# A four-layer modulated convolution stack with FFN: x without its zero column, no second filler, another order of steps

## What was changed

x is stored for the kernel without the zero column at its head, and lands in a buffer with 15 unused columns and a zero column ahead of it, which VectorE now clears itself; the rows that are sent are 512 floats (2048 bytes) where they were 513. The second call of the filler, `keep_busy(4)`, is taken out. `conv_h0(0)` stands ahead of `demod()`. The lists of ScalarE, VectorE and TensorE have another order; apart from the filler they hold the same steps. The lists are cut here after the first third; further down, steps also move by a few places, and the last steps stay (FFN of pair 3).

```diff
@@ -48,6 +48,7 @@
     SB = S // P
     N = S // 2
     XW = S + 1
+    XPAD = 15
     OD = 3 * (N + 1)
     HW = OD + N + 2
     GW = 2 * 3 * (N + 2)
@@ -105,7 +106,7 @@
         stage = sb("stage", [P, 3, CH // 2 * 3 * P])
 
 
-        X = sb("X", [P, 2, 2, XW])
+        X = sb("X", [P, 2, 2, XPAD + XW])
         XS = sb("XS", [P, 2, 2, XW], F32R)
         H = sb("H", [P, 2, HW])
         R32 = sb("R32", [P, 2, 12 * C])
@@ -236,7 +237,7 @@
             return qrB[C:P, 4 * C * a:4 * C * a + 3 * C].rearrange("p (t c) -> p t c", c=C)
 
         def x_cols(i, a):
-            return X[:, i % 2, a, :]
+            return X[:, i % 2, a, XPAD:]
 
         def h_raw_cols(i, a):
 
@@ -279,7 +280,7 @@
         @block.sync
         def _(sp):
             def load_x(i):
-                sp.dma_start(X[:, i % 2, :, :], x_pairs[i - 1]).then_inc(x_landed[i % 2], 16)
+                sp.dma_start(X[:, i % 2, :, XPAD + 1:], x_pairs[i - 1]).then_inc(x_landed[i % 2], 16)
 
             def load_ffn(r, half):
                 sp.dma_start(ffn_raw(r, CH // 2 * half, CH // 2 * (half + 1)),
@@ -293,11 +294,11 @@
 
             sp.dma_start(mod[:], mods).then_inc(l_mod, 16)
             sp.dma_start(stat32[:, H_TAB:Q_TAB, :], conv_tabs[:, 0:4, :]).then_inc(l_htab, 16)
-            sp.dma_start(x_cols(0, 0), x_first[0]).then_inc(x0_landed[0], 16)
+            sp.dma_start(x_cols(0, 0)[:, 1:], x_first[0]).then_inc(x0_landed[0], 16)
             sp.dma_start(conv_w[:], conv_sq).then_inc(l_sq, 16)
             sp.wait_ge(dve_zeros, 1)
             load_taps(1, 4, 3, l_w3)
-            sp.dma_start(x_cols(0, 1), x_first[1]).then_inc(x0_landed[1], 16)
+            sp.dma_start(x_cols(0, 1)[:, 1:], x_first[1]).then_inc(x0_landed[1], 16)
             load_taps(0, 3, 4, l_w1)
             sp.dma_start(w_edge[:], conv_edge).then_inc(l_ends, 16)
             sp.dma_start(x_edge[:].rearrange("c t b -> c (t b)"), x_ends).then_inc(l_ends, 16)
@@ -466,6 +467,7 @@
 
             def split_x(i, a):
                 act.wait_ge(x_landed[i % 2], 16 * ((i + 1) // 2))
+                act.wait_ge(dve_zeros, 1)
                 act.wait_ge(s0_ready, 1)
                 if i > 1:
                     act.wait_ge(h_psum, upto(i - 1, a))
@@ -550,94 +552,94 @@
                 act.wait_ge(l_lora, 16)
                 nc.scalar.activation(BT[:], lb_raw, ACT.Copy).then_inc(bt_hi, 1)
 
+            h_table0(0)
             h_table_hi()
+            h_table0(1)
             square_weights()
-            h_table0(0)
             root()
-            h_table0(1)
             t_scale0(0)
-            h_from_psum(0, 0)
             t_scale0(1)
             edge_taps()
+            h_from_psum(0, 0)
             qr_table_hi()
-            split_x(1, 0)
+            h_columns(0, 0)
             q_scale0(0)
             q_scale0(1)
+            scale_t(1, 0)
+            split_x(1, 0)
             h_from_psum(0, 1)
+            scale_t(1, 1)
+            h_columns(0, 1)
+            r_from_psum(0, 0)
             ffn_hi(0, 0)
-            scale_t(1, 0)
-            h_columns(0, 0)
-            r_from_psum(0, 0)
+            r_from_psum(0, 1)
+            h_from_psum(1, 0)
             ffn_hi(0, 1)
-            split_x(1, 1)
-            h_columns(0, 1)
-            h_from_psum(1, 0)
-            r_from_psum(0, 1)
-            scale_t(1, 1)
-            y_from_psum(0, 0)
-            ffn_hi(1, 0)
-            h_columns(1, 0)
-            scale_t(2, 0)
             q_split(1, 0)
...
@@ -649,6 +651,7 @@
                 return t.unsqueeze(1).broadcast_to([t.shape[0], n, B])
 
             nc.vector.memset(warm[:], 1.0).then_inc(warm_ready, 1)
+            nc.vector.memset(X[:, :, :, XPAD:XPAD + 1], 0.0)
             nc.vector.memset(taps[:], 0.0).then_inc(dve_zeros, 1)
             for t in (s_sq[:], R32[0:C, :, 7 * C:8 * C], R32[C:P, :, 0:C], R0[0:C, :, 7 * C:8 * C],
                       R0[C:P, :, 0:C], stat32[:, R_TAB:R_TAB + 1, :], stat32[:, BLOCKS - 1:BLOCKS, :]):
@@ -920,125 +923,125 @@
                 dve.wait_ge(ye_scaled, 1)
                 nc.vector.tensor_scalar(y_fix[:], y_fix[:], conv_b[:, 3:4], None, ALU.add).then_inc(edges_ready, 1)
 
+            first_scale()
             all_scales()
-            first_scale()
+            later_scales()
+            edge_biases()
+            h_table_lo()
             square_scales()
             sum_weights()
             t_tap_sums()
             variance()
-            later_scales()
+            t_taps()
             demod_roots()
             scale_e2()
             scale_e3()
-            t_taps()
+            r_tap_sums()
             scale_b0()
-            h_table_lo()
-            r_tap_sums()
-            edge_biases()
+            scale_e1()
+            edge_h()
+            edge_h_columns()
             r_taps()
-            edge_h()
-            scale_e1()
             edge_h_scale()
             qr_table_lo()
-            edge_h_columns()
             edge_u_scale()
             edge_u_bias()
+            scale_t(1, 0)
+            edge_u_outermost()
             split_x(1, 0)
-            edge_u_outermost()
-            ffn_lo(0, 0)
             r_odd_from_psum(0, 0)
             edge_v_scale()
             edge_v_bias()
+            scale_t(1, 1)
+            r_odd_from_psum(0, 1)
             h_differences(0, 0)
             r_sums(0, 0)
-            scale_t(1, 0)
-            split_x(1, 1)
             edge_y_scale()
+            ffn_lo(0, 0)
+            h_differences(0, 1)
             edge_y_bias()
-            r_odd_from_psum(0, 1)
-            scale_t(1, 1)
-            h_differences(0, 1)
-            y_from_psum(0, 0)
             r_sums(0, 1)
-            h_differences(1, 0)
-            ffn_lo(0, 2)
             q_split(1, 0)
...
@@ -1108,6 +1111,7 @@
             def conv_h0(a):
 
                 pe.wait_ge(x0_landed[a], 16)
+                pe.wait_ge(dve_zeros, 1)
                 pe.wait_ge(h_tab0_ready, a + 1)
                 even, odd, next_even = x_cols(0, a)[:, 0:N], x_cols(0, a)[:, N + 1:XW], x_cols(0, a)[:, 1:N + 1]
                 for half, xs in ((0, (even, odd)), (N, (odd, next_even))):
@@ -1249,102 +1253,101 @@
             first_modulation()
             modulations()
             keep_busy(6)
+            conv_h0(0)
             demod()
-            conv_h0(0)
             conv_h0(1)
             edge_h()
             make_q0()
-            keep_busy(4)
             edge_u()
             make_r0()
             edge_v()
             conv_h(1, 0)
             edge_y()
+            make_q(1)
             conv_y0(0)
-            make_q(1)
+            make_r(1)
+            conv_y0(1)
             turn_y(0, 0)
-            conv_y0(1)
-            make_r(1)
+            make_q(2)
+            conv_h(1, 1)
+            conv_y(1, 0)
             turn_y(0, 1)
-            conv_h(1, 1)
-            make_q(2)
+            conv_h(2, 0)
+            make_r(2)
             ffn(0, 0, 0, 6)
             ffn(0, 0, 6, 12)
             ffn(0, 0, 12, 18)
             ffn(0, 0, 18, 24)
-            conv_y(1, 0)
             ffn(0, 1, 0, 6)
-            make_r(2)
             ffn(0, 1, 6, 12)
+            turn_y(1, 0)
             ffn(0, 1, 12, 18)
-            conv_h(2, 0)
             ffn(0, 1, 18, 24)
-            turn_y(1, 0)
+            ffn(0, 2, 0, 6)
             conv_y(1, 1)
+            ffn(0, 2, 6, 12)
+            turn_z(0)
             make_q(3)
-            ffn(0, 2, 0, 6)
-            ffn(0, 2, 6, 12)
+            turn_y(1, 1)
             conv_h(2, 1)
             ffn(0, 2, 12, 18)
-            make_r(3)
...
@@ -1402,7 +1405,7 @@
         pairs[:, :, :, :, 2:] = x[own].reshape(B // 2, 2, C, T).transpose(0, 2, 1, 3)[:, None]
         pairs = pairs.reshape(B // 2, 2, C, 2, T // 2 + 1, 2)
         pairs = np.stack([pairs[:, e, :, :, :, e] for e in range(2)], axis=1).reshape(B // 2, P, 2, -1)
-        pairs = np.concatenate([pairs[..., 0::2], pairs[..., 1::2]], axis=3)
+        pairs = np.concatenate([pairs[..., 0::2], pairs[..., 1::2]], axis=3)[..., 1:]
         arrays = {"x": x[own], "x_first": pairs[0].transpose(1, 0, 2), "x_pairs": pairs[1:], "x_ends": ends, "mods": np.concatenate([cond[own].T] + columns + [mod_cols], axis=1)} | shared
         maps.append({name: np.ascontiguousarray(a) for name, a in arrays.items()})
 
```

More of the change, by code:

```diff
@@ L576, in _ @@
-            scale_t(1, 1)
-            y_from_psum(0, 0)
-            ffn_hi(1, 0)
-            h_columns(1, 0)
-            scale_t(2, 0)
             q_split(1, 0)
             q_split(1, 1)
-            yt_out(0, 0)
+            h_columns(1, 0)
+            split_x(1, 1)
+            y_from_psum(0, 0)
+            scale_t(2, 0)
+            scale_t(2, 1)
             h_split(1, 0)
-            scale_t(2, 1)
-            y_from_psum(0, 1)
             r_from_psum(1, 0)
             r_from_psum(1, 1)
-            yt_out(0, 1)
+            y_from_psum(0, 1)
@@ L590, in _ @@
             r_split(1, 0)
+            yt_out(0, 0)
+            split_x(2, 0)
```

(185 more changed lines are left out.)

## What the kernel has to compute

```python
def _layer(x, style, w, b, mw, mb, typ):
    s = style @ mw.T + mb
    weight = SCALE * w * s[:, None, :, None]
    demod = lax.rsqrt(jnp.sum(weight * weight, axis=(2, 3)) + EPS)
    weight = weight * demod[:, :, None, None]
    ...
out = x                                       # x: 64 samples x 64 channels x 1024
for i, typ in enumerate(('same', 'upsample', 'same', 'downsample')):
    out = _layer(out, cond, weights[i], biases[i], mod_w[i], mod_b[i], typ)
# FFN on rows of 1024
base_out = jnp.einsum('bth,oh->bto', out, W_up)
top1 = jnp.argmax(out_flat @ gate_w.T + expert_bias, axis=-1)
z = jnp.einsum('nh,erh->ner', out_flat, lora_A)
d = jnp.einsum('ner,ehr->neh', z, lora_B)
result = x + base_out + the d of the expert top1
```

## Where the time went without the edit

| | before |
|---|---|
| time, median of 3 runs | 119.73 us (119.14 to 119.92) |
| the profiled execution: its own time | 119.33 us |
| the profiled execution: span of the slowest core | 117.0 us |
| spans of the 8 cores | 114.2 to 117.0 us |
| TensorE matmul busy | 109.7 us, 94% |
| TensorE weight load busy | 103.9 us, 89% |
| VectorE / ScalarE / GpSimd busy | 79.0 us (68%) / 57.7 us (49%) / 21.7 us (19%) |
| mean DMA rate over the span | 105 GB/s |

### Profiler output for the unedited kernel

The page is one execution under the profiler, slowest core; times in us unless marked ns, Lnnn a source line. Parts: engine busy times, 40 slices in busy tenths (PEclk is TensorE's granted clock), DMA queues, the critical chain, the costliest instruction groups (busy, mean ns, idle before and its releaser), DMA issues.

```text
span 117.0 us, 2012 instructions; the slowest of 8 cores (114.2 to 117.0 us)
## 1 busy us (share of the span) xinstructions
PE 109.7 (94%) x717; PEld 103.9 (89%) x717; DVE 79.0 (68%) x176; ACT 57.7 (49%) x103; POOL 21.7 (19%) x45
## 2 busy tenths in 40 slices
PE   4978999999998999969999999999999999999990
PEld 4967877798797999959999999999999999999980
DVE  5318739999999999998999699632947322514111
ACT  5132568599849988987854760145920022200000
POOL 6001079601200000199960010000000000000000
PEclk9999999999999999999999999999999999999999
DMA  3498889981081040291000000093000830055004
GB/s 91 122 246 221 215 272 320 314 289 72 3 197 71 0 140 0 52 254 53 6 0 0 0 0 6 0 244 115 3 0 6 210 148 0 0 175 183 6 0 179
DMA packets 4969, 12.32 MB, mean 105 GB/s; under 512 B 576, under 2 KB 2624, under 8 KB 4960
## 3 DMA queue, kind: packets, MB, share of 16 engines
q1 hardware_dynamic: 4960, 12.20, 35.4%
HBM read 10.10 MB, written 2.10 MB: 104 GB/s over the span
## 4 chain that ended last, share of the span: by engine, by line
PE 64%; DVE 23%; issue 5%; DMA 5%; SPq 1%; ACT 0%; DVEq 0%
PE f2B L1226 14%; PE f1B L1226 11%; PE f0B L1226 8%; PE yB L1197 6%; DMA conv_w<-conv_sq 5%; DVE WT L794 4%; PE h0B L1115 3%; PE qrB L1169 3%; PE tB L1210 3%; DVE TT L773 3%; PE h1B L1129 2%; PE h1B L1197 2%; DVE R L818 2%; PE h1B L1115 2%; PE yB L1182 1%
## 5 line engine op out<-in xcount | busy, mean ns | idle before, releaser
L1226 PE MATMUL f2B<-WT,YT 128*128 128x384 f32 x96 | 18.4, 339 | 0.0
L1226 PE MATMUL f1B<-WT,YT 128*128 128x384 f32 x96 | 18.2, 338 | 0.0
L1226 PEld LDWEIGHTS f2B<-WT,YT 128*128 128x128 f32 x96 | 16.5, 188 | 0.0
L1226 PEld LDWEIGHTS f1B<-WT,YT 128*128 128x128 f32 x96 | 16.4, 188 | 0.0
L1226 PE MATMUL f0B<-WT,YT 128*128 128x292 f32 x96 | 14.1, 299 | 0.0
L1226 PEld LDWEIGHTS f0B<-WT,YT 128*128 128x128 f32 x96 | 13.2, 188 | 0.1
L392 POOL TENSOR_TENSOR WT<-stage,WT 128x768 fp32r<-128x768 f32 x4 | 7.9, 2006 | 17.9 <-ACT WT L547 17.9
L838 DVE SCALAR_TENSOR_TENSOR Y<-yB,d_all,mid 128x510 f32<-128x510 f32 x8 | 6.0, 744 | 6.9 <-PE yB L1197 6.9
L844 DVE TENSOR_TENSOR YT<-tB,YT 128x512 fp32r<-128x512 f32 x8 | 5.5, 688 | 7.1 <-ACT YT L537 7.0
L537 ACT ACTIVATE YT<-tB 128x512 fp32r<-128x512 f32 x8 | 4.8, 597 | 9.8 <-PE tB L1210 9.6
L1197 PE MATMUL yB<-G,RR 128*128 128x256 f32 x72 | 9.6, 282 | 0.0
(11 more groups left out here) (166 smaller groups left out, 213.5 us busy)
## 6 DMA issues: line engine op xcount, KB each, us to landing
rows<-x SPq DMA_DIRECT2D x4, 512.0 KB, 5.3
X<-x_pairs SPq DMA_DIRECT2D x3, 513.0 KB, 7.0
rows<-ffn_w SPq DMA_DIRECT2D x2, 768.0 KB, 14.4
stage<-ffn_w SPq DMA_DIRECT2D x2, 768.0 KB, 11.1
out<-rows SPq DMA_DIRECT2D x3, 512.0 KB, 4.1
stage<-ffn_w SPq DMA_DIRECT2D x2, 584.0 KB, 10.2
X<-x_first SPq DMA_DIRECT2D x2, 256.5 KB, 5.7
stage<-lora_b SPq DMA_DIRECT2D x1, 384.0 KB, 3.7
```

Of the source, the lines that this page charges most:

```text
L1226: mm = pe.matmul(fB[r][:, 0:n], YT[:, j % 2, w, c, :], WT[:, m, c, n0:n0 + n], start=(k == 0), stop=(k == FP - 1))
```

## On the chip

Slower: a run takes 5.8% more time than it did.

| | before | after |
|---|---|---|
| time, median | 119.54 us (4 runs, 119.14 to 119.92) | 126.13 us (4 runs, 125.53 to 127.03) |
| ratio after / before | | 1.058 (95% interval 1.053 to 1.064) |
| the profiled execution: its own time; span of the slowest core | 119.33; 117.0 us | 126.38; 124.0 us |
| spans of the 8 cores | 114.2 to 117.0 us | 121.2 to 124.0 us |
| mean granted TensorE clock of the cores | 0.995 to 1.000 | 0.963 to 0.986 |

The change makes the kernel 5.8% slower. TensorE's busy time is hardly more (110.4 us of matmuls where there were 109.7), its idle time is: 13.6 us of the span where there were 7.3. The busy time also hides a loss: the filler has left and the first convolutions are faster, but a stretch of the middle runs at half clock. Page of the changed kernel: busy shares, then the 40 slices.

The account below looks back on a forecast made before the run. The prediction took TensorE as the bound, with VectorE full in the middle; gains of 1.05 (filler), 1.06 (idle), 0.8 (pace) and 0.3 us (middle order) summed to 3.2 us, so 116.5 us, range 114.6 to 118.5.

Parts of the forecast that it names:

- TensorE bounds this kernel: Whole kernel: TensorE is busy 94% of the span; in the middle VectorE is full beside it, 9.92 of 10.00 us.
- The new order in the middle may remove small waits: Middle: the reordered lists may remove small waits but cannot beat a full VectorE; a gain of 0.3 us.
- The idle 1.06 us close: Start: TensorE's wait for the summed weight squares ahead of the demodulation closes, a gain of 1.06 us.
- the convolution's pace gives 0.8 us: First convolutions: without the gap the fast matmul pace comes earlier, up to 1.49 us back, taken as 0.8 us.
- The filler's 1.05 us leave: Start, between the first table and the edge columns: filler work leaves TensorE, a gain of 1.05 us.
- the later demodulation costs nothing: Start: demodulation begins 1 to 2.5 us later, but the table still fits behind the second sample's convolution; counted as nothing.
- the 2.9 us foreseen at the start: Start: the gains of 1.05 us from filler, 1.06 us from the closed wait and 0.8 us from pace, together.
- The way to the other side that was named: Front gain eaten where VectorE is full, late demodulation opens a microsecond gap where the filler stood; about 120.5 us.
- The 2048 byte rows move the same bytes: Loads of x: rows of 2048 bytes move the same bytes, counted as nothing.

Follow-up runs that it names:

- the kernel with more of the middle mended: Changed kernel with the tail's old order, VectorE's yt_out(1, 0), scale_t(3, 1) and r_sums(2, 0) ahead of route(0), TensorE's FFN matmuls ahead of the transpose: 123.72 us.

## Looking back

### Why the prediction was wrong

The forecast was 116.5 us, faster; measured were 126.13 us, 5.8% slower than before. The main cause is the new order of the three lists in the middle: TensorE waits 3.63 us for VectorE ahead of the transpose of z, and 2.94 us more are lost in the groups behind the wait, which run at a granted clock of 0.50. With the old lists put back (filler still out, first convolution still first, x still in 2048 byte rows) the kernel took 120.91 us, 1.4% above the kernel before and not 5.8%.

- **TensorE bounds this kernel, and in the middle VectorE is full beside it (9.92 of 10.00 us busy).** Right, and the most useful row of the profile before, read the wrong way. Where both engines are full, a step moved forward on one list is a step too late on another. What was missing was slack: VectorE was busy 4.92 of 5.00 us while TensorE stood still.
- **"The new order in the middle may remove small waits but cannot beat a full VectorE; I take 0.3 us" of gain.** This is the step that failed. Its real term is a loss of 6.6 us on the slowest core (3.63 + 2.94), with the wrong sign. The lists in full showed the signs of it: VectorE's `route(0)` had moved ahead of `yt_out(1, 0)`, which TensorE's transpose of z waits for, and `turn_z(0)` had moved ahead of FFN matmuls that needed nothing. Filling the wait with products that do nothing, so that the step behind it starts as late as before, brought the clock there back to 1.00 and the time to 123.77 us: the clock cost 1.8 us on the steps behind the wait, 2.3 us in the time of the slowest core. With 12 FFN matmuls moved ahead of the wait, in TensorE's list alone, the kernel took 124.92 us. With the chain that TensorE needs put ahead of the routing in VectorE's list, the FFN matmuls ahead of the transpose and the tail's old order, the 3.63 us wait was gone and the kernel took 123.72 us, with a wait of 2.00 us elsewhere, for a step that ScalarE's list now has late.
- **VectorE held up by GpSimd was put at nothing: it was not in the sum at all.** A VectorE sum that takes 0.42 us took 2.60 us beside a GpSimd step of 2.35 us. With that GpSimd step cut from 1024 to 8 columns, the rest left out, the wait fell from 3.63 to 1.48 us, the clock held behind it on all eight cores, and the kernel took 122.56 us. The kernel before had such stretched steps too (2.07 us for one of 0.41, 2.35 us for one of 0.68), but none that TensorE waited for so long. The Trainium skill, page "SBUF — State Buffer", section "SBUF: two separate sides", says that VectorE and GpSimd share a pair of ports as an exclusive lock that is held for a whole instruction, also against a VectorE instruction with two inputs in SBUF, as this sum is. The trace agrees: the GpSimd step started first, and the sum ended 0.28 us behind it (57.56 against 57.28 us), as it did behind the cut one (55.61 against 55.33 us).
- **The idle 1.06 us close, and the convolution's pace gives 0.8 us.** Right as far as it went. The wait ahead of the demodulation vanished, and the two convolutions took 3.16 and 2.00 us and not 3.78 and 2.29, a gain of 0.91 us; the edge matmul behind them began 2.25 us earlier.
- **The filler's 1.05 us leave, and the later demodulation costs nothing.** The prediction followed the demodulation's chain only up to the first table. The next edge matmul needs VectorE's scaled edge columns, from the demodulation again, and waited 1.99 us where the filler had stood; the VectorE step it waited for took 1.98 us beside GpSimd's sums (0.77 us before). So of the 2.9 us foreseen at the start 1.2 us reached the middle. On two other cores the clock fell behind this wait as well, and the ten matmuls of the next table took 3.65 and 3.69 us and not 2.43 us. The changed kernel with the filler put back was not run. The way to the other side that was named, a gap where the filler stood and TensorE waiting where VectorE is full, is in kind what happened, though TensorE waited for a transpose and not for the convolution steps; it was priced at 120.5 us, without the clock, and a kernel slower by over 1% had a chance of 0.05.
- **The end was not in the sum.** The adds of pair 2 had moved behind the routing of pair 3, and its low-rank product behind five FFN groups (30 matmuls), so the last x rows were asked for at 112.8 us and not at 103.2, and 4.6 us passed from the last matmul to the end of the slowest core, 1.7 us more than before. With that order alone put back the kernel took 125.09 us, 1.0 us less.
- **"The 2048 byte rows move the same bytes; I count nothing."** No run tests the rows alone. x landed in a median of 5.2 us and not 5.7 us, and with those rows and the old lists six of the eight cores had spans of 116.1 to 116.9 us, within the range of the kernel before; no cost of them shows. The bytes are the same to the tenth of a MB, but the DMA packets are 5353 and not 4969: 384 more, 128 for each of the three loads of a pair, whose two samples no longer touch in the buffer.

The terms close on the slowest core: 3.63 + 2.94 lost in the middle, 1.7 in the tail, 1.25 gained at the start, 7.0 us in sum, the difference of the spans (124.0 and 117.0 us). What share of the middle's loss is order and what contention is not settled: either mend alone left a wait of 1.5 to 2.0 us, and both together were not tried. With the old lists GpSimd stretched VectorE's steps too, and no wait of TensorE in the middle was over 0.91 us, so the new order is what let it count. The last 1.4% that the old lists did not bring back stand in the start: ScalarE's old list scales the tables too late for a convolution ahead of the demodulation (waits of 0.79 and 1.04 us), and on the slowest core both convolutions took 3.75 us.

### What to carry to other kernels

When a diff reorders the lists of several engines that are all full, take each wait of the bounding engine and follow its producer through the other lists: what stands ahead of it there now, and what does that wait for. Put independent matmuls ahead of a step that depends on a full engine, never behind it, and price a wait on TensorE with the clock it may cost: here the clock's fall behind 3.6 us of waiting cost 1.8 us more. A step that frees the last load (the add ahead of the final row fetch) belongs to the critical path although no engine is busy with it.

### What the runs showed of the hardware that had not been expected

- The clock can fall behind waits much shorter than 3.6 us, and not on all cores alike. With a wait of about 1.57 us and 0.20 us more behind it, five of the eight cores ran the next convolution in 2.85 to 2.90 us and three in 1.65 us, in one execution of one kernel. Behind a wait of 2.00 us, in another kernel, two cores lost it and six kept it; behind one of 1.48 us all eight kept it. The Trainium skill, page "TensorE: Matmul & The Clock Gate", section "Why this matters for your kernels", advises against long idle gaps between bursts of matmuls. The runs agree for the gap of 3.63 us, which dropped the clock on all eight cores, and products that do nothing, put into it, held the clock at 1.00; where waits of 1.5 to 2.0 us dropped it too, the measurement decides.
- The granted clock in the records does not show the pace at the start: with 1.00 in every early stretch, the same group of eight matmuls took 3.75 us on one core and 1.97 us on another, in one execution.
- What a kept clock gains can be paid back where the next step depends on a late engine: with 12 FFN matmuls moved ahead of the wait, TensorE waited 0.72 us at the next table on a core that had lost the clock, and 2.00 us on one that had kept it.
- A very small VectorE step can last as long as the GpSimd steps beside it: one on 4 columns that takes 0.22 us elsewhere took 1.07 us in the changed kernel, and 1.97 us in the kernel with more of the middle mended.
